# Moving two score products, the output product and the turned sums within TensorE's order of an attention stage

## The diff under test

In TensorE's order of a step, the scores of steps 16 and 20 come behind the turn of that step, and the spread of a step comes ahead of `finish`, which at step 6 holds the first half of the output product. `finish` and `spread` meet in one step only where both have work: step 6 is the only one (`finish` has work at steps 5, 6 and 8, `spread` at 2, 6, 10 and so on).

```diff
     FOLD_VALUES_AT = 16
+    SCORE_LATE = (16, 20)
...
             def round_(b, p):
                 for s in range(STEPS):
-                    if s % HPT == 0 and cross_in_round(b):
+                    if s % HPT == 0 and s not in SCORE_LATE and cross_in_round(b):
                         score(b - 1, s, p)
                     if turn_at(b, s):
                         turn(b, s, *turn_at(b, s))
+                    if s in SCORE_LATE and cross_in_round(b):
+                        score(b - 1, s, p)
+                    if group_at(b, s, SPREAD_LAG):
+                        spread(*group_at(b, s, SPREAD_LAG))
                     if tail_in_round(b):
                         finish(b, s)
-                    if group_at(b, s, SPREAD_LAG):
-                        spread(*group_at(b, s, SPREAD_LAG))
                     if group_at(b, s, WEIGH_LAG):
```

## The computation

```python
scores = jnp.einsum('bhqd,bhkd->bhqk', q, k) * scale          # 8 heads of 32, S = 512
scores = scores + _skew_relative_to_absolute(rel_scores)
weights = jax.nn.softmax(scores, axis=-1)
context = jnp.einsum('bhqk,bhkd->bhqd', weights, v)
context = context + jnp.einsum('bhqr,rd->bhqd', rel_weights, emb_v)
return jnp.einsum('oi,bis->bos', wo, context) + bo[:, None]
```

## Where the time went without the edit

| | before |
|---|---|
| time, median of 3 runs | 2624.51 us |
| profiled execution | 2619.07 us, span 2617.3 us |
| mean granted TensorE clock | 0.982 |
| TensorE busy over the span | 2413.0 us (92%) |
| VectorE busy over the span | 2034.3 us (78%) |
| ScalarE busy over the span | 1129.2 us (43%) |
| from 700 to 900 us: TensorE, VectorE, ScalarE busy | 187.98, 140.67, 132.00 us of 200 |

### Its profile

The page is one execution under the profiler, slowest core; times in us unless marked ns, Lnnn a source line. Parts: engine busy times, 40 slices in busy tenths (PEclk is TensorE's granted clock), DMA queues, the critical chain, the costliest instruction groups (busy, mean ns, idle before and its releaser), DMA issues. The chain is left out here.

```text
span 2617.3 us, 40783 instructions
## 1 busy us (share of the span) xinstructions
PE 2413.0 (92%) x12856; PEld 1332.0 (51%) x12856; DVE 2034.3 (78%) x5959; ACT 1129.2 (43%) x2623; POOL 1081.2 (41%) x1566
## 2 busy tenths in 40 slices
PE   6889999999999999999987699999999999999985
PEld 4456556565656656566554344444444444444432
DVE  1466766777676776767654289999999999999997
ACT  2256666666666666666666122222222222122210
POOL 1133333333333333333333155555555555555552
PEclk9999999999999999999999899999999999999997
DMA  3044545445554444445454599999999999999996
GB/s 109 23 124 125 161 131 151 118 143 149 157 142 128 142 139 146 125 134 161 137 144 144 200 359 384 384 385 386 387 392 385 383 382 385 383 385 382 385 374 260
DMA packets 292741, 622.47 MB, mean 238 GB/s; under 512 B 162352, under 2 KB 163376, under 8 KB 292528
## 3 DMA queue, kind: packets, MB, share of 16 engines
q0 software_dynamic: 83968, 438.34, 44.4%
q1 hardware_dynamic: 174768, 80.85, 11.5%
q10 hardware_dynamic: 33792, 100.67, 11.3%
HBM read 577.80 MB, written 142.61 MB: 275 GB/s over the span
## 5 line engine op out<-in xcount | busy, mean ns | idle before, releaser
L1103 DVE CUSTOM_DVE_ANT_0 scores<-s_bank,added 128x512 f32<-128x512 f32 x512 | 350.2, 687 | 228.8 <-PE s_bank L597 183.5
L1406 PE MATMUL l_bank<-fold,xn_tf 128*128 128x512 f32 x1024 | 452.1, 595 | 4.7 <-DMA fold<-fold_dram 2.6
L913 ACT ACTIVATE probs<-scores,nmx 128x512 f32<-128x512 f32 x512 | 373.1, 729 | 108.1 <-DVE nmx L1103 102.2
L1380 POOL DMA_INDIRECT out_rows<-rows_out,rows_now x256 | 272.2, 1063 | 353.1 <-PE out_ps L1452 284.5
L919 ACT COPY prob_t<-t_bank 128x512 f32<-128x512 f32 x512 | 299.3, 585 | 203.3 <-PE t_bank L607 202.8
L529 POOL TENSOR_TENSOR added<-mask_add,band 128x136 f32<-128x136 f32 (+1 forms) x512 | 246.9, 484 | 338.1 <-DVE nmx L1103 337.0
L1371 POOL DMA_INDIRECT in_rows<-rows_in,rows_now x256 | 310.5, 1213 | 137.3 <-DVE hid L1631 69.8
L607 PEld LDWEIGHTS t_bank<-ident,probs 128*128 128x128 f32 x2048 | 234.4, 142 | 174.7 <-issue 118.7
L1406 PEld LDWEIGHTS l_bank<-fold,xn_tf 128*128 128x128 f32 x1024 | 195.3, 191 | 250.3 <-issue 247.7
L607 PE MATMUL t_bank<-ident,probs 128*128 128x128 f32 x2048 | 316.0, 280 | 5.6 <-ACT prob_t L919 3.4
L1495 ACT COPY sims<-l_bank 128x512 f32<-128x512 f32 x128 | 74.9, 585 | 562.1 <-PE l_bank L1406 562.1
(11 more groups left out here) (188 smaller groups left out, 3715.3 us busy)
## 6 DMA issues: line engine op xcount, KB each, us to landing
rows_in<-in_in_b_dram ACTq DMA_DIRECT2D x16, 2048.0 KB, 8.8
rows_out<-in_out_a_dram ACTq DMA_DIRECT2D x16, 2048.0 KB, 9.0
rows_in<-in_in_a_dram ACTq DMA_DIRECT2D x16, 1024.0 KB, 8.2
rows_out<-in_out_b_dram ACTq DMA_DIRECT2D x16, 1024.0 KB, 5.5
rel_scratch<-rel_pad SPq DMA_DIRECT2D x16, 640.0 KB, 3.0
band<-rel_scratch SPq DMA_DIRECT2D x512, 20.0 KB, 2.3
prob_scratch<-probs SPq DMA_DIRECT2D x512, 20.0 KB, 2.2
near<-prob_scratch SPq DMA_DIRECT2D x64, 156.1 KB, 3.2
```

Of the source, the lines that this page charges most:

```text
L913: nc.scalar.activation(prob_tile(s % PSLOTS), scores[:, s % 2, :], ACT.Exp, bias=nmx[:, s:s + 1], scale=-1.0, accum_out=lsum[:, s:s + 1]). ...
L1103: nc.vector.tensor_tensor_reduce(out=scores[:, s % 2, :], in0=s_bank[s % HPT][:, 0:L], in1=added[:, s % 2, :], scale=-1.0, scalar=-NEG, op ...
L1380: nc.gpsimd.indirect_dma_start(out_rows[:, h, :], None, rows_out, bass.IndirectOffsetOnAxis(rows_now[:, odd, h:h + 1], 0)).then_inc(out_lo ...
L1406: ins = nc.tensor.matmul(l_bank[c % 2][:], xn_t[:, k, :], fold[:, k, c * BANK:(c + 1) * BANK], start=(k == 0), stop=(k == KD - 1))
```

## Forecast, written ahead of the run

TensorE, busy about 94% of each attention round of some 84 us, was taken as the bound. Step 20's 0.6 us, nothing for step 16 and step 6's 0.27 us gave 0.87 us times 16 rounds, 14 us: 2611 us, range 2600 to 2621.

## Timing with the edit

Run time stayed within half a per cent, down by 0.28%.

The changed kernel takes 2615.59 us, median of 13 runs (2609.15 to 2619.90); the kernel before took 2624.35 us beside it (13 runs). The ratio is 0.9972, with a 95% interval of 0.9962 to 0.9982: 0.28% faster, some 5 to 10 us. The profiled execution took 2614.47 us (span 2612.7 us).

A forecast was written before the change was run, and what follows sets the result against it.

The forecast's parts named there:

- Direction and cause: Attention stage: filling TensorE's idle gaps with moved work shortens rounds; chance 0.81 of being faster by over 0.2%.
- Nothing for step 16: Scores of step 16: VectorE's own chain sets step 20, so time given here returns as a longer wait there; 0 us.
- About 0.6 us a round for step 20: Scores of step 20: a 0.66 us turn of probabilities moves into the 0.65 us gap ahead; about 0.6 us a round.
- its bank should be free: Turns moved ahead of the scores at steps 16 and 20: inputs two steps old, bank free, gap filled almost wholly.
- strongest way to end slower: Steps 16 and 20: turn waits for ScalarE's exponentials or its bank, holding back VectorE 0.5 us each; about 2636 us; slower 0.05.
- 0.27 us a round for the turned sums: Step 6: the turned sums move into the gap ahead of the output product, gaining 0.27 us a round.
- Sixteen rounds: Attention stage: 16 rounds have this work, each gaining 0.87 us, 14 us in all.

## Afterwards

### Why the prediction was right, and which of its terms were too large

**Direction and cause: right.** The prediction said that TensorE bounds the attention stage, that pieces put into its gaps shorten the round, and that the gap before the scores of step 16 would give nothing. The kernel became 0.28% faster (2624.35 to 2615.59 us, ratio 0.9972, interval 0.9962 to 0.9982), for this reason: at step 20 TensorE turns the probabilities while it waits for VectorE, and that work no longer lies behind the scores. With the scores of step 20 late and nothing else changed, a round took 83.06 us for 83.54, and the kernel ran at 0.9978 of its time before (interval 0.9967 to 0.9988): this is the main cause. Three terms of the sum were too large, as told below, so that 14 us were forecast and 8.8 us measured.

**Nothing for step 16: right, and shown.** The prediction argued that VectorE's own chain from step 16 to step 20 sets when the scores of step 20 can be issued. With the scores of step 16 late alone, the kernel took 2621.95 us for 2621.32, a round 83.54 us as before, and from the scores of step 16 to those of step 20 it stayed 8.39 us (8.40 before). The idle time had moved behind step 16: 0.28 us before the values product and 0.69 us before step 20. That VectorE's chain is what sets step 20 was shown from the other side as well: with two of its instructions moved out of that stretch and TensorE's order as before, the gap at step 20 vanished and the round fell by 0.60 us.

**About 0.6 us a round for step 20: too large by a fifth.** The prediction let a turn of 0.66 us fill the gap of 0.65 us almost wholly. The step that failed is "its bank should be free". The turn finds its bank still full for 0.18 us, as ScalarE empties two banks just then, and the scores behind it start 0.08 to 0.12 us later than they could. The term measured 0.48 us a round alone and 0.51 us within the change. The prediction's strongest way to end slower was such a turn that waits and holds back VectorE, by 0.5 us at both steps; it does happen at step 20, at about a fifth of that size, and not at step 16, where the scores still come when VectorE is ready.

**0.27 us a round for the turned sums: too large by more than half.** The term was read from the duration that the row shows. But a single turn overlaps its neighbours in TensorE: in the timeline before, the turned sums start at 829.76 and the next turn at 829.87 us, so that the slot is 0.11 us. With this piece moved alone a round took 0.11 us less (83.43 for 83.54). The rows of the kernel before:

```profile
829.76 0.27 PE L613 MATMUL acc_bank<-ident,linv_wide 128*128 128x128 f32 x1
829.87 0.60 PE L607 MATMUL t_bank<-ident,probs 128*128 128x128 f32 x4
```

**Sixteen rounds: too many.** The prediction multiplied by 16 rounds. In the traces twelve rounds gain 0.63 us each, and the first gains 0.40 us, since it has no gap at step 20 of its own; that makes 7.9 us. In the thirteenth full round the gap before step 20 had been 0.23 us only, and TensorE was 0.18 us further ahead behind step 20 than at the round's start. Later in that round, around a wait of 2.77 us before score products, the granted clock fell to 0.50, the lower of its two levels, in both traces, for about 3 us before and about 7 us in the changed kernel. The score products behind that wait took 1.41 us before and 2.09 us in the changed kernel, and the stretch took 0.9 us back. Later rounds differ by up to 0.7 us even between the kernel before and the one with only step 16 late, so the gain cannot be read there. From the first scores to the last `near_c` turn the profiled execution is 7.9 us shorter (1298.9 for 1306.8 us). The median times differ by 8.8 us, with 5 to 10 us inside the interval, so a sum of about 8 us fits them. The range, 2600 to 2621 us, held the time although the sum was 5 us too large.

### What to carry to other kernels

A gap in an engine's order is worth filling where the engine that it waits for has slack afterwards. If that other engine runs a chain without idle time through to the next meeting point, what is put into the first gap comes back as a wait at the second. So in a row of gaps behind one chain, fill the last one, and the earlier ones only if the last has room for what they push on: alone, the late scores of the first gap gave 0.00 us a round and those of the last 0.48 us. In rounds whose last gap was already closed, those of the first gave 0.00 us, those of the last cost 0.12 us, and both together gave about 0.4 us.

Price a short piece of TensorE by the distance from its start to the next start, not by its shown duration: the turned sums showed 0.27 us and were worth 0.11 us.

### What the runs showed that was not expected

VectorE's copy of the inverse sums (128x128) takes 0.23 to 0.28 us in 114 of its 128 instances, but about 1.02 us in twelve, once a round between the score rows of steps 17 and 18, in the middle of the very chain that sets step 20. VectorE and GpSimd in the kernel before:

```profile
856.39 1.03 DVE L1115 COPY linv_wide<-linv 128x128 f32<-128x128 f32 x1
856.63 1.06 DVE L999 TENSOR_SCALAR x<-x,mom,rstd 128x512 f32<-128x512 f32 x1
857.61 0.67 DVE L1103 CUSTOM_DVE_ANT_0 scores<-s_bank,added 128x512 f32<-128x512 f32 x1
```

```profile
856.07 0.76 POOL L491 DMA_DIRECT2D x_in<-in_x_dram  x1
856.86 1.14 POOL L529 TENSOR_TENSOR added<-mask_add,band 128x132 f32<-128x132 f32 x2
```

The slow copy coincides with GpSimd issuing the load of the next x and then adding a band. The kernel before has one full round without that load, the thirteenth counted by the `near_c` turns, and there the copy is short although the adds are there (from 1274.41 us, on GpSimd):

```profile
1274.72 0.23 DVE L1115 COPY linv_wide<-linv 128x128 f32<-128x128 f32 x1
```

```profile
1277.30 1.14 PE L597 MATMUL s_bank<-ck,cq 32*128 32x512 f32 x8 [0.23 <-DVE nmx L1103]
```

From the scores of step 16 to those of step 20 that round takes 7.97 us (1269.33 to 1277.30) where 8.40 us are usual: so the gap of 0.65 us before step 20 holds about 0.4 us that go with the load; VectorE's rows in between are the same ones. In another round the copy starts 0.67 us after the issue of the load and not 0.32 us, and takes 0.69 us; in both cases it ends about 1.35 us after the start of that issue, so its end goes with GpSimd's work and not with its own start. The Trainium skill, page "SBUF — State Buffer", section "SBUF: two separate sides", says that VectorE and GpSimd share a port pair that one instruction holds whole while the other waits; the long copy fits that, 1.02 us with the load, while beside an add alone the copy takes 0.23 to 0.28 us. No run moved the load, so whether the port is the reason stays open.

The slow copy explains a size that was missed. With VectorE's two rows of the third norm, 0.54 us each, moved from steps 16 and 17 to 22 and 23, the chain from step 16 to step 20 became 0.58 us shorter and not 1.08 us. The second of them had run beside the slow copy, from whose start to the next scores 1.22 us pass with the tile (856.39 to 857.61) and 1.07 us without it, as the trace with the norm moved shows:

```profile
851.56 1.02 DVE L1115 COPY linv_wide<-linv 128x128 f32<-128x128 f32 x1
852.63 0.69 DVE L1103 CUSTOM_DVE_ANT_0 scores<-s_bank,added 128x512 f32<-128x512 f32 x1
```
